# Flamingo block on one core: projections reordered with keys and values first, GpSimd left out of four stage borders, 18 default-row copies moved from attention to dispatch

### What is the reference?

```python
# layer 0, cross attention: per token the 16 heads attend to each other
Q = q @ Wq.T + bq ; K = k @ Wk.T + bk ; V = v @ Wv.T + bv      # q: normalised x; k, v: ctx
weight = softmax(einsum('bshd,bsgd->bshg', Q, K))
attn   = einsum('bshg,bsgd->bshd', weight, V) @ Wo.T + bo
# layer 0, mixture of 16 experts (6 chosen per token) and one shared expert
probs = softmax(xf @ gate_w.T) ; idx = top_k(probs + gate_b, 6)
y = sum over experts of c[:, e] * (silu(xf @ W1.T + B1) * (xf @ W3.T + B3)) @ W2.T + B2 ; y + shared(xf)
# layer 1: a decayed scan over time in place of attention, then a mixture of 64 experts (8 chosen per token)
```

### What does the change do?

1. **Projections.** TensorE makes keys and values of groups 0, 1 and 2 before the first transposes, and then, per group g, keys and values of g + 3, transposes of g + 1, queries of g. Keys and values are stored by one DMA per group, queries by another. SP issues the weights and the first `ctx` group ahead of `x`. `q_pad` becomes two tensors; the first lies outside of what stage A uses, so that its zeros and the queries of group 0 are written in stage A, and the scores of group 0 stand on TensorE before the border of A.
2. **Default rows.** Half as many are made and written to `void_d` (`VE` is 8 instead of 16). GpSimd clears `k_diag[1]` and `v_diag` before it waits for that write. It copies 8 times in stage A as before. The other 18 copies go to ScalarE: 6 at the start of G0, 3 each at the head of the first four turns of its loop, with a wait for the copies issued two groups before. GpSimd waits, from the third group on, for the copies that cover the slots of the group that it writes.
3. **Borders.** GpSimd no longer ends G0, H0, M, H1 and I1; SP waits for the landed rows instead, and at H0 and H1 the waits for landed results go behind the border, to the engines that need them. GpSimd still waits for H0 and I1, and its drain after the memsets at the start of M (`wk_pad`) stays.

```diff
-VE = 16
+VE = VT
...
+        VOID_A, VOID_G = 2 * GT, L0.tiles // NG // VT
+        def voids_of(g):
+            return VOID_A + VOID_G * (g - 2)
+        def voids_landed(eng, g):
+            eng.wait_ge(void0_st[g % 2], 16 * VOID_G * (g // 2))
...
+        ended_by = {"A": 5, "B": 5, "G0": 4, "H0": 4, "M": 4, "H1": 4, "I1": 4}
+        def wait_stage(eng, name):
+            eng.wait_ge(stage_done, sum(ended_by[s] for s in stages[:stages.index(name) + 1]))
         def end_stage(eng, name):
-            n = stages.index(name) + 1
             eng.drain().then_inc(stage_done, 1)
-            eng.wait_ge(stage_done, 5 * n)
+            wait_stage(eng, name)
+        def rows_landed(eng, L):
+            for s in range(NB):
+                eng.wait_ge(lay[L.name]["row_st"][s], 16 * GT * L.K * (NG // NB))
...
@@ SP @@
             load(a_w[:], wqkvT.rearrange("(a p) n -> p a n", p=P))
+            a_context(0)
             load(a_b[:], bqkv)
+            x_load(0)
             load(tgate[:], gates.partition_broadcast(P))
+            a_context(1)
+            for q in range(1, 4):
+                x_load(q)
+            for g in range(2, NG):
+                a_context(g)
...
-            sp.wait_ge(qkv_st[0], 16 * 2)
+            sp.wait_ge(kv_st[0], 16)
             k_load(0, 0)
             v_load(0)
-            sp.wait_ge(qkv_st[1], 16 * 2)
+            sp.wait_ge(q_st, 16)
+            q_load(0, 0)
+            sp.wait_ge(kv_st[1], 16)
             k_load(1, 1)
             end_stage(sp, "A")
-            q_load(0, 0)
             q_load(1, 1)
...
             load(w_bias[:], exp0b.partition_broadcast(P))
+            rows_landed(sp, L0)
             end_stage(sp, "G0")
...
+            rows_landed(sp, L1)
             end_stage(sp, "M")
             slots(L1)
             end_stage(sp, "H1")
+            results_landed(sp, L1)
@@ GpSimd @@
-            voids_in(0, n_void // 3)
+            for i in range(VOID_A):
+                pool.dma_start(default_rows[i], default_tiles).then_inc(void_in, 16)
+                pool.wait_ge(void_in, 16 * i + 32)
             end_stage(pool, "A")
...
-            voids_in(n_void // 3, n_void)
...
                     pool.wait_ge(g_slot, done[L.name] + g + 1)
+                    if L is L0 and g >= 2:
+                        voids_landed(pool, g)
...
             dispatch(L0)
-            dispatched(L0)
-            end_stage(pool, "G0")
             experts(L0)
-            end_stage(pool, "H0")
+            wait_stage(pool, "H0")
...
             pool.drain().then_inc(wk_pad, 1)
             numbers(L1)
             dispatch(L1)
-            dispatched(L1)
-            end_stage(pool, "M")
             experts(L1)
-            end_stage(pool, "H1")
-            end_stage(pool, "I1")
+            results_landed(pool, L1)
+            wait_stage(pool, "I1")
@@ TensorE @@
+            for g in range(3):
+                keys_and_values(g)
+            transposes(0)
+            for g in range(NG):
+                if g + 3 < NG:
+                    keys_and_values(g + 3)
+                if g + 1 < NG:
+                    transposes(g + 1)
+                queries(g)
+            pe.drain().then_inc(stage_done, 1)
...
             pe.wait_ge(pad_zero, 1)
+            pe.wait_ge(xT_ready, NG)
             scores_of(0, 0, 0, False)
+            wait_stage(pe, "A")
+            pe.wait_ge(pad_zero, 2)
             exponentials_back(0, 0)
@@ ScalarE @@
+            def voids_in(g):
+                if g >= 4:
+                    voids_landed(act, g - 2)
+                for i in range(voids_of(g), voids_of(g + 1)):
+                    act.dma_start(default_rows[i], default_tiles).then_inc(void0_st[g % 2], 16)
+            voids_in(2)
+            voids_in(3)
             deviations(L0, 1)
...
             for g in range(NG):
+                if g + 4 < NG:
+                    voids_in(g + 4)
                 for q in range(3):
                     shared_gate(g, q)
@@ VectorE @@
+            for side in (slice(0, HEADS), slice(2 * HEADS, 3 * HEADS)):
+                dve.memset(q_pad[0][:, side], 0.0)
+            dve.drain().then_inc(pad_zero, 1)
...
             for side in (slice(0, HEADS), slice(2 * HEADS, 3 * HEADS)):
-                dve.memset(q_pad[:, :, side], 0.0)
+                dve.memset(q_pad[1][:, side], 0.0)
                 dve.memset(pT_pad[:, :, side], 0.0)
```

More of the change, by code:

```diff
@@ L280, in flamingo @@
         gate_in = sem("gate_in")
-        gate1_in = sem("gate1_in")
         shared_in = sem("shared_in")
-        void0_st = sem("void0_st")
+        void0_st = [sem(f"void0_st{s}") for s in range(2)]
         diag_zero = sem("diag_zero")
@@ L308, in flamingo @@
                 row_st=[sem(f"row_st{n}{s}") for s in range(RS)],
-                x_in=[sem(f"x_in{n}{s}") for s in range(NB)],
+                x_in=[sem(f"x_in{n}{s}") for s in range(NB_OF[n])],
                 ix_ready=sem(f"ix_ready{n}"),
@@ L711, in experts @@
                     body(b)
-                for s in range(YB):
-                    pool.wait_ge(q["y_st"][s], 16 * (L.tiles // YB))
             pool.wait_ge(sc_done, NG)
@@ L757, in transposes, with projection, keys_and_values @@
                 m.then_inc(tr_done, 1)
+            def projection(j, src):
+                for c in range(KC):
+                    m = pe.matmul(ps[:, 2 + j, :], a_w[:, (j // KC) * KC + c, (j % KC) * P:(j % KC) * P + P],
+                                  src[:, c, :], start=(c == 0), stop=(c == KC - 1))
+                return m
+            def keys_and_values(g):
+                pe.wait_ge(ctx_in[g % 2], 16 * (g // 2) + 16)
+                for j in range(2 * KC):
+                    if g:
+                        pe.wait_ge(kv_out, 2 * KC * (g - 1) + j + 1)
+                    projection(j, a_ctx[:, g % 2]).then_inc(kv_done, 1)
@@ L760, in _, with queries @@
+            def queries(g):
+                pe.wait_ge(xT_ready, g + 1)
+                for j in range(KC):
+                    if g:
+                        pe.wait_ge(q_out, KC * (g - 1) + j + 1)
+                    projection(2 * KC + j, a_xT[:, g % 2]).then_inc(q_done, 1)
             pe.wait_ge(const_ready, 4)
             pe.wait_ge(in_sem, 16 * n_load["A"])
-            with pe.Fori(0, NG // 2) as b:
-                for s in range(2):
-                    g = 2 * b + s
-                    transposes(g, s)
-                    pe.wait_ge(ctx_in[s], 16 * b + 16)
-                    for j in range(3 * KC):
-                        if j == 2 * KC:
-                            pe.wait_ge(xT_ready, g + 2)
-                        pe.wait_ge(proj_out, 6 * g + j + 1)
-                        src = a_ctx if j < 2 * KC else a_xT
-                        for c in range(KC):
-                            m = pe.matmul(ps[:, 2 + j, :],
-                                          a_w[:, (j // KC) * KC + c, (j % KC) * P:(j % KC) * P + P],
-                                          src[:, s, c, :], start=(c == 0), stop=(c == KC - 1))
-                        m.then_inc(proj_done, 1)
@@ new lines, in queries_out @@
+            def queries_out(g):
+                if g:
+                    act.wait_ge(q_st, 16 * g)
+                for j in range(KC):
+                    act.wait_ge(q_done, KC * g + j + 1)
+                    act.activation(a_q[:, j, :], ps[:, 2 + 2 * KC + j, :], ACT.Identity,
+                                   bias=a_b[:, 2 * KC + j:2 * KC + j + 1]).then_inc(q_out, 1)
+                act.wait_ge(q_out, KC * (g + 1))
+                act.dma_start(kv_v[g, :, 2 * KC:3 * KC], a_q[:]).then_inc(q_st, 16)
@@ L1091, in _, with rows_turned @@
+            def rows_turned(g):
+                act.wait_ge(tr_done, g + 1)
+                if g >= 2:
+                    act.wait_ge(q_done, KC * (g - 1))
+                for c in range(KC):
+                    m = act.copy(a_xT[:, g % 2, c, :], ps[:, c, :])
+                m.then_inc(xT_ready, 1)
             act.wait_ge(in_sem, 16 * n_load["A"])
             act.activation(tgate[:], tgate[:], ACT.Tanh).then_inc(tanh_done, 1)
-            std(1)
-            qkv_v = qkv_d.rearrange("u j (c p) n -> u p (j c) n", p=P)
@@ L1095, in _ @@
[L1095 to L1109 removed]
+            keys_and_values_out(0)
@@ L1110, in _ @@
+            keys_and_values_out(1)
+            act.wait_ge(var_ready, 1)
+            act.activation(rstd[:], mean_v[:], ACT.Sqrt).then_inc(std_ready, 1)
+            keys_and_values_out(2)
+            rows_turned(0)
+            for g in range(NG):
+                if g + 3 < NG:
+                    keys_and_values_out(g + 3)
+                if g + 1 < NG:
+                    rows_turned(g + 1)
+                queries_out(g)
             for s in range(2):
-                act.wait_ge(qkv_st[s], 16 * (NG // 2 + 1))
+                act.wait_ge(kv_st[s], 16 * (NG // 2))
@@ L1112, in _ @@
+            act.wait_ge(q_st, 16 * NG)
             end_stage(act, "A")
```

140 lines of the change are left out of this document (66 added, 74 removed).

### What does the profiler show before the change?

The page is one execution under the profiler, slowest core; times in us unless marked ns, Lnnn a source line. Parts: engine busy times, 40 slices in busy tenths (PEclk is TensorE's granted clock), DMA queues, the critical chain, the costliest instruction groups (busy, mean ns, idle before and its releaser), DMA issues. The chain is left out here.

```text
span 2201.8 us, 36092 instructions
## 1 busy us (share of the span) xinstructions
PE 1711.8 (78%) x9338; PEld 1228.3 (56%) x9338; DVE 1316.8 (60%) x3675; ACT 706.4 (32%) x1956; POOL 1057.1 (48%) x1049
## 2 busy tenths in 40 slices
PE   1968689688828999999998666676206999999993
PEld 0436466454516777777775333333206998888872
DVE  5112124565614567777776688989713667777774
ACT  1421122222203333333332233323203555454441
POOL 5013000757762333343333017777774666666662
PEclk9989899798968999999999777677557999999996
DMA  6865763833345677877642217333664668888884
GB/s 194 304 163 173 239 168 101 300 123 111 110 153 205 239 257 260 291 267 280 230 159 104 87 48 261 131 128 124 230 248 143 199 192 282 284 274 277 284 276 177
DMA packets 243971, 444.65 MB, mean 202 GB/s; under 512 B 92432, under 2 KB 174480, under 8 KB 241040
## 3 DMA queue, kind: packets, MB, share of 16 engines
q1 hardware_dynamic: 168352, 237.46, 34.2%
q0 software_dynamic: 48624, 166.30, 20.6%
q10 hardware_dynamic: 26816, 38.80, 5.2%
HBM read 281.09 MB, written 237.60 MB: 236 GB/s over the span
## 5 line engine op out<-in xcount | busy, mean ns | idle before, releaser
L959 PE MATMUL ps<-w_all,h_xT 128*128 x2112 | 548.1, 383 | 0.0
L976 PE MATMUL ps<-w_all,h_hT 89*128 (+1 forms) x1472 | 416.4, 387 | 0.0
L706 POOL DMA_INDIRECT y_b<-h_y,h_ix x320 | 321.2, 1004 | 194.5 <-issue 123.3
L706 POOL DMA_INDIRECT y_a<-h_y,h_ix x208 | 208.0, 1000 | 345.9 <-DVE h_y L1720 334.7
L959 PEld LDWEIGHTS ps<-w_all,h_xT 128*128 128x128 f32 x2112 | 345.4, 192 | 46.2 <-issue 0.8
L689 POOL DMA_INDIRECT xs_b<-h_x,slot_of x256 | 267.2, 1044 | 169.6 <-DVE slot_of L1569 92.2
L952 PE MATMUL ps<-ident,h_x 128*128 128x128 f32 x1056 | 205.4, 275 | 113.8 <-DMA h_x<-xs_b 71.5
L1720 DVE TENSOR_SCALAR h_y<-ps,h_sum 128x256 f32<-128x256 f32 x528 | 253.9, 481 | 36.7 <-issue 26.1
L976 PEld LDWEIGHTS ps<-w_all,h_hT 89*128 89x128 f32 (+1 forms) x1472 | 239.6, 191 | 29.0 <-issue 0.4
L689 POOL DMA_INDIRECT xs_a<-h_x,slot_of x192 | 191.7, 999 | 118.3 <-issue 57.9
L952 PEld LDWEIGHTS ps<-ident,h_x 128*128 128x128 f32 x1056 | 148.4, 142 | 173.9 <-issue 112.2
(11 more groups left out here) (241 smaller groups left out, 2251.3 us busy)
## 6 DMA issues: line engine op xcount, KB each, us to landing
xs_b<-void_d SPq DMA_DIRECT2D x40, 1128.0 KB
h_x<-xs_b SPq DMA_DIRECT2D x80, 564.0 KB, 7.7
xs_a<-void_d POOLq DMA_DIRECT2D x26, 1128.0 KB, 5.8
h_x<-xs_a SPq DMA_DIRECT2D x52, 564.0 KB, 4.1
h_c<-y_a ACTq DMA_DIRECT2D x28, 768.0 KB, 5.9
w_all<-in_exp SPq DMA_DIRECT2D x6, 2560.0 KB, 23.0
h_x<-y_b SPq DMA_DIRECT2D x28, 512.0 KB
s_b<-y_b SPq DMA_DIRECT2D x28, 512.0 KB
```

Source lines behind the costliest of these rows:

```text
L706: pool.indirect_dma_start(y_d[L.name], bass.IndirectOffsetOnAxis(ap=h_ix[:, s:s + 1], axis=0), h_y[:, s % YB, :], None).then_inc(q["y_st"] ...
L959: m = pe.matmul(ps[:, 2 + s % 2, 0:2 * L.H], h_xT[:, s % 2, c, :], w_all[:, bass.ds(e * L.W + c * 2 * L.H, 2 * L.H)], start=(c == 0), stop ...
L976: m = pe.matmul(ps[:, 6 + s % 2, 0:D], h_hT[0:w, s % 2, j, :], w_all[0:w, bass.ds(e * L.W + L.up0 + j * D, D)], start=(j == 0), stop=(j == ...
```

### What were the times without the change?

| what | us |
|---|---|
| median of 3 runs (2201.47 to 2207.07) | 2205.35 |
| the profiled execution, its own time | 2203.81 |
| its span from first to last instruction | 2201.8 |
| stage A, to GpSimd's, ScalarE's and the others' border | 0 to 145 |
| attention (B) | 145 to 388 |
| dispatch of layer 0 (G0) | 388 to 663 |
| experts of layer 0 (H0) | 663 to 1218 |
| layer 1's scan, gate and dispatch (M) | 1218 to 1665 |
| layer 1's experts and the end (H1, I1) | 1665 to 2202 |

### Did it help?

Faster: a run takes 3.8% less time than it did.

The changed kernel takes 2121.45 us (median of 4 runs, 2119.08 to 2124.62), the kernel before 2204.64 us beside it (4 runs): a ratio of 0.9624, 95% interval 0.9605 to 0.9644. The forecast was 2115 us with a range of 2098 to 2135. The profiled execution took 2119.88 us (span 2118.2), 83.9 us less than that of before, where the forecast's sum was 90.1 us less.

The account below looks back on a forecast made before the run. Bounds: TensorE in stage A (x's load before it), small loads in attention, indirect DMAs in dispatch. Front -45, attention -32.5, copies +3, borders -15.6 give -90.1 us: 2203.8 to 2113.7, plus 1.5 for the median, 2115 us; range 2098 to 2135.

Parts of the forecast that it names:

- The sum: Whole program: -45 - 32.5 + 3 - 15.6 = -90.1 us against the kernel before.
- The front: Program start to attention's first maxima: they come at 117 us instead of 162.18, -45 us, between -52 and -32.
- TensorE is thus done at 12.5 + 2 + 89.4 = 104 us: Stage A: start at 12.5 us, 2 us for cold first matmuls, 89.4 us for eight groups of TensorE work.
- The 2 us set aside for crowding: Ahead of attention's first maxima: 2 us added because nearly the same transfers must pass in 110 instead of 145 us.
- the third rival: Stage A bound by DMAs: chained copies or last stores end 10 to 13 us later, 2127 us; chance 0.1.
- Attention: Attention without GpSimd's copies: TensorE's own work sets the pace, -32.5 us, between -25 and -33.
- The period of 22.1 us: Attention, groups 2 to 5: three periods of 22.1 us, 66.3 us, instead of 98.8 us.
- The copies: Dispatch of layer 0: the 18 copies issued by ScalarE cost +3 us, bounds 0 to +20 us.
- The second rival: Start of dispatch: copies land late, ScalarE stalls up to 17 us and slot_of of group 2 too, 2132 us; chance 0.12.
- Borders and drains: Stage borders: GpSimd's drain leaves G0 and M, -7.8 us each; nothing won at H0 or the end.
- The first rival: H0 and program end: GpSimd's late drains cost nothing, 2106 us with the end free, 2098 with both; chance 0.26.
- The fourth rival: Dispatch: copies starve GpSimd's row writes, 18 x 5.8 = 104.4 us lost, 2217 us; chance 0.04.

### Why was the prediction right, and where it was not?

**The sum** was 6.2 us too low, made up of a front that won 3.3 us less, a dispatch 10.5 us dearer, an attention 4.5 us better and 3 us of others. That it came so close is in part luck: 13.8 us of errors one way met 7.5 us the other way.

**The front, -41.7 for -45.** The step "TensorE is thus done at 12.5 + 2 + 89.4 = 104 us" failed by 6.8 us (110.8). The start came at 11.16 us, 1.3 earlier than taken and just below the stated bounds, and the slow first matmuls (1.06 us each until about 16 us, 0.59 later) cost some 3 us instead of 2, so the two balance; missing were the wait for the single buffer of queries and the fall of the clock behind it, 6.7 us. The 2 us set aside for crowding covered a part. The DMA share was forecast at 0.95 and is 1.01, and the third rival, a stage bound by DMAs, came by half: the store of queries that the next eviction waited for landed after 7.8 us, where 4.5 was reckoned for such a store, and the border came at 115.4 us, not 110. But it was the single buffer that made the late store cost: once the buffers are free, the border comes at 109.7 us at almost the same share (0.97 from 31 to 97 us). One reading was wrong without harm to the sum: that the load of x kept TensorE from its transposes until 45.91 us. It was VectorE beside GpSimd's memsets. The reordered memsets, which the text mentions and gives no price of their own, are worth 9 us alone in the kernel before (11.5 in the profile).

**Attention, -37.0 for -32.5.** The mechanism was right: without copies TensorE's work is the bound. The period of 22.1 us is the mean of the last two before, 22.4 and 21.8 us, when the copies were over; TensorE was busy throughout them at a granted clock of 1.00. In the changed kernel it is 21.3. So the three periods from group 2 to 5 won 34.4 us for 32.5. The rest came from two periods that were given nothing: from group 1 to 2, 19.6 us instead of 20.8, and from 5 to 6, 20.8 instead of 22.4.

**The copies, +13.5 for +3.** This is the step that failed. I looked for the cost at ScalarE (issue, its wait for the first three copies, 14 us of slack) and found little, rightly; the cost was at TensorE, behind a load of SyncE. The second rival had the condition, no room for nine more copies, which the share of 1.02 bears out, and a price near the true one (17 us against 14.3 more waiting for slot_of), but the wrong victim. (A share near 1 did not cost by itself, as the run with three copies shows.) Its even sharing between queues was wrong as well: the copies took 69.8% of the engines' time and SyncE's queue 18.4%. As for the Trainium skill's rule there ("DMA: Bandwidth & Descriptors", Issuing engines are not separate DMA queues), the trace agrees: issued by ScalarE, the copies load the same engines, and the share rose from 0.68 to 1.02.

**Borders and drains** came as forecast, -7.8 and -8.0 for -7.8 each, 8.80 us at wk_pad, 8.87 us at the end. The first rival falls: the drain began 23 us after the last scatter (2085.94) and cost 8.87 us all the same. The some 12 ns of the Trainium skill's "VectorE: DVE Perf Modes" for the frame's drains hold for four of the engines here (7 to 19 ns). GpSimd's takes 41 ns where another drain stands ahead, and 8.87 us where none does. The fourth rival falls too: no write took over 1.9 us.

The remaining 3 us, in the experts' stages, were not traced further.

### What carries over to other kernels?

Before bulk transfers move into another stage, list the loads that the in-order engine needs there within the next tens of microseconds, with their slack, not only the waits of the engine that issues; three copies ahead of such a load cost nothing, six cost 13.5 us. A cost that falls due once (here GpSimd's drain behind indirect DMAs) goes where its engine is idle, not merely off one border. And where an engine's instruction takes several times what the same one takes elsewhere, look at what its neighbour does at that time: such a row hid behind a label that read like a load.

### What did the hardware show that was not expected?

- **VectorE held by GpSimd's memsets.** A TENSOR_SCALAR on 128x32 took 3.69 instead of 0.18 us, one on 128x256 up to 7.09 us, about one memset (6.95); statistics (2.71 us for eight) and a TENSOR_TENSOR (0.21 us) beside the same memsets took their usual time; one that stood behind two held instructions took 3.53. The Trainium skill ("SBUF — State Buffer", SBUF: two separate sides) has a port pair that the two engines share, and that an instruction of GpSimd, or one of VectorE in a two-port mode, takes for its whole length; the trace agrees.
- **Queues do not share by bytes.** With copies in packets of 25 KB (5.13 MB / 205) beside loads in packets of 3.1 KB (1.38 MB / 447), the copies moved 3.7 times the bytes. The Trainium skill ("DMA: Bandwidth & Descriptors", Queues, rings and completion order) says that the engines alternate between queues by packet; the direction agrees, but equal counts of packets would give 8 times. Whether its packets are those that the profile counts is not shown.
- **A drain of GpSimd behind indirect DMAs** took 7.9 to 8.9 us in the kernels read here, behind 192 to 576 of them, 2 or 23 us after the last (10.8 us where it began ahead of the last), and the next one 0.04 to 0.05 us, or 0.25 behind an iota.
